# Layer 2: the stores of a head's probabilities move from SyncE's queue to ScalarE's

## The diff under test

The function that issues the two stores of a head's probabilities goes from SyncE's program to ScalarE's, with the same transfers, the same semaphores and the same two waits. ScalarE calls it in the last item of a head, behind that item's exponential and the copy that follows it, ahead of the copies of the turned hidden layer and of the turned band. SyncE keeps the store of the relative terms, their two reads and the read of the band.

```diff
@@ SyncE @@
-                def send_band(k):
-
-                    if k >= SLOTS:
-                        sp.wait_ge(*of_head(band_read, k - SLOTS))
-                    sp.wait_ge(*exp_made.at(NT * (k + 1)))
-                    for rows, cols in windows():
-                        whole = prob[rows, k % 3, :]
-                        band_of_prob = bass.AP(whole.tensor, whole.offset + cols.start,
-                                               [list(whole.ap[0]), [STEP, NT], [1, cols.stop - cols.start]])
-                        sp.dma_start(straight(band_dram, k)[rows, :, cols], band_of_prob).then_inc(band_sent[k % SLOTS].sem, 16)
-
...
                 for turn in range(HN + 2):
                     if turn + LEAD < HN:
                         send_rel(turn + LEAD)
-                    if 0 <= turn - 1 < HN:
-                        send_band(turn - 1)
                     if turn + LEAD - 1 < HN:
                         read_rel(turn + LEAD - 1)
...
@@ ScalarE @@
+                def send_band(k):
+
+                    if k >= SLOTS:
+                        act.wait_ge(*of_head(band_read, k - SLOTS))
+                    act.wait_ge(*exp_made.at(NT * (k + 1)))
+                    for rows, cols in windows():
+                        whole = prob[rows, k % 3, :]
+                        band_of_prob = bass.AP(whole.tensor, whole.offset + cols.start,
+                                               [list(whole.ap[0]), [STEP, NT], [1, cols.stop - cols.start]])
+                        act.dma_start(straight(band_dram, k)[rows, :, cols], band_of_prob).then_inc(band_sent[k % SLOTS].sem, 16)
+
...
                     if 0 <= n - 3 < ITEMS and kept_by_act(n - 3):
                         keep(n - 3)
+                    if n < ITEMS and n % NT == NT - 1:
+                        send_band(n // NT)
                     if n - 1 in HIDDEN_AT:
                         keep_hidden(HIDDEN_AT.index(n - 1))
                     if n % NT == 3 and 0 <= n // NT - LAG < HN:
```

## The program it belongs to

```python
def _L2_attn_ref(x, w_attn, w_proj, embk, embv):
    N_HEAD = 16
    B, T, C = x.shape
    H = N_HEAD
    d = C // H
    qkv = x @ w_attn
    q, k, v = jnp.split(qkv, 3, axis=2)
    ...
    idx = jnp.arange(T)
    rel = jnp.tril(idx[:, None] - idx[None, :])
    rk = embk[rel]
    rv = embv[rel]
    scale = 1.0 / np.sqrt(d).astype(np.float32)
    att = jnp.einsum('bhtd,bhsd->bhts', q, k) * scale + jnp.einsum('bhtd,tsd->bhts', q, rk)
    causal = idx[None, :] <= idx[:, None]
    att = jnp.where(causal[None, None], att, -jnp.inf)
    att = jax.nn.softmax(att, axis=-1)
    y = jnp.einsum('bhts,bhsd->bhtd', att, v) + jnp.einsum('bhts,tsd->bhtd', att, rv)
    y = y.transpose(0, 2, 1, 3).reshape(B, T, C)
    return y @ w_proj
...
    x = x + s * g          # s: attention, g: silu of the feed-forward part
    xn = _layernorm(x, axis=-1)
    s = _L2_attn_ref(xn, L2_attn_w_attn, L2_attn_w_proj, L2_attn_embk, L2_attn_embv)
    g = _silu(_L2_ffn_ref(xn, L2_ffn_w_gate, L2_ffn_w_up, L2_ffn_w_down))
    x = x + s * g
```

## Where the time went without the edit

| | before |
|---|---|
| time, median of 3 | 492.17 us (491.85 to 544.57) |
| the profiled execution's own time | 491.92 us |
| span of the profiled core (core 5) | 489.7 us |
| spans of the 8 cores | 480.1 to 489.7 us |
| granted TensorE clock of the cores | 0.958 to 0.982 |
| PE busy | 421.9 us, 86% |
| VectorE (DVE) busy | 322.4 us, 66% |
| ScalarE (ACT) busy | 264.1 us, 54% |
| heads of layer 2 in the span | about 262 to 352 us |
| ACT busy between 262 and 352 us | 63.1 us |
| DVE busy there | 64.9 us |
| PE busy there | 69.3 us |
| DMA share there, in four stretches | 0.89, 1.05, 0.99, 0.83 |

### One profiled run, no edit

The page is one execution under the profiler, slowest core; times in us unless marked ns, Lnnn a source line. Parts: engine busy times, 40 slices in busy tenths (PEclk is TensorE's granted clock), DMA queues, the critical chain, the costliest instruction groups (busy, mean ns, idle before and its releaser), DMA issues. The chain is left out here.

```text
span 489.7 us, 8591 instructions; the slowest of 8 cores (480.1 to 489.7 us)
## 1 busy us (share of the span) xinstructions
PE 421.9 (86%) x2962; PEld 300.4 (61%) x2962; DVE 322.4 (66%) x806; ACT 264.1 (54%) x663; POOL 70.1 (14%) x138
## 2 busy tenths in 40 slices
PE   3799999999999978987784867769859899999995
PEld 2466757776689467987463545557634566777543
DVE  1589898998865836787665987846534567772116
ACT  3456677686655646663335666877522522215770
POOL 2114325234321102220520000000000000000000
PEclk9999999999999989999787989999989899999998
DMA  5876000000000290000388999999689650000000
GB/s 128 214 201 171 25 21 3 21 23 22 1 23 23 71 242 12 1 1 0 72 207 228 193 218 254 265 254 233 143 218 272 167 85 1 1 1 6 1 0 23
DMA packets 66904, 49.53 MB, mean 101 GB/s; under 512 B 7271, under 2 KB 62619, under 8 KB 66715
## 3 DMA queue, kind: packets, MB, share of 16 engines
q1 hardware_dynamic: 65806, 48.19, 40.1%
q10 hardware_dynamic: 864, 0.79, 0.5%
q0 software_dynamic: 192, 0.01, 0.0%
HBM read 30.81 MB, written 18.09 MB: 100 GB/s over the span
## 5 line engine op out<-in xcount | busy, mean ns | idle before, releaser
L1766 ACT ACTIVATE c_prob<-c_pS,c_low 128x128 f32<-128x128 f32 (+1 forms) x64 | 34.8, 544 | 25.4 <-DVE c_low L1670 25.0
L2267 ACT ACTIVATE d_hid<-d_pX 128x512 f32<-128x512 f32 x32 | 18.9, 599 | 45.5 <-PE d_pX L2337 45.5
L2337 PE MATMUL d_pX<-d_xnT,wup 128*128 128x512 f32 x64 | 33.7, 639 | 2.2 <-ACT d_hid L2267 2.1
L1883 PE MATMUL c_pT<-c_ident,c_prob 128*128 128x128 f32 x160 | 30.3, 290 | 4.0 <-ACT c_probT L1773 3.2
L2348 PE MATMUL d_pX<-d_wdown,d_hid 128*128 128x128 f32 x224 | 29.6, 279 | 0.0
L1026 PE MATMUL a_pG<-a_projected,a_wg 128*128 128x512 f32 x48 | 25.8, 619 | 3.5 <-DVE a_act_in L532 3.5
L2348 PEld LDWEIGHTS d_pX<-d_wdown,d_hid 128*128 128x128 f32 x224 | 27.0, 192 | 1.9 <-issue 1.0
L2286 ACT ACTIVATE d_probT<-d_pX 128x512 f32<-128x512 f32 (+1 forms) x48 | 20.9, 565 | 8.4 <-PE d_pX L2381 5.0
L757 ACT ACTIVATE a_prob<-a_pS,a_low 128x128 f32<-128x128 f32 (+3 forms) x32 | 16.9, 527 | 15.4 <-DVE a_low L544 15.4
L1877 PE MATMUL c_pS<-k_terms,q_terms 128*128 128x128 bf16 (+1 forms) x64 | 20.2, 320 | 5.7 <-ACT c_prob L1766 5.4
L1033 PE MATMUL a_pU<-a_projected,a_wu 128*128 128x512 f32 x48 | 24.7, 597 | 0.1
(11 more groups left out here) (450 smaller groups left out, 1126.0 us busy)
## 6 DMA issues: line engine op xcount, KB each, us to landing
band_dram<-c_prob SPq DMA_DIRECT2D x32, 192.0 KB, 4.9
c_rel<-rel_dram SPq DMA_DIRECT2D x26, 192.0 KB, 5.6
rel_dram<-c_by_place SPq DMA_DIRECT2D x16, 256.0 KB, 5.6
c_band<-band_dram SPq DMA_DIRECT2D x16, 256.0 KB, 5.5
x_all<-x SPq DMA_DIRECT2D x8, 256.0 KB, 6.2
rel_dram<-a_beside SPq DMA_DIRECT2D x8, 256.0 KB, 4.2
ln_rows<-a_ln SPq DMA_DIRECT2D x8, 256.0 KB, 2.4
wup<-L_upT SPq DMA_DIRECT2D x8, 256.0 KB, 6.7
```

The lines of the kernel that those rows point to most:

```text
L1766: act.activation(prob[:, h % 3, at_prob(n):at_prob(n) + k_of(n)], pS[:, n % SB, 0:k_of(n)], ACT.Exp, bias=low[:, n:n + 1], scale=-1.0, acc ...
L1883: last = pe.transpose(pT[:, bank_of["item", n], u * P:(u + 1) * P], prob[:, n // NT % 3, at_prob(n) + u * P:at_prob(n) + (u + 1) * P], ide ...
L2267: act.activation(hid[:, e % 2, c, :], up_bank(n), ACT.Gelu).then_inc(hid_made.sem, 1)
L2337: pe.matmul(up_bank(n), wup[:, e, c * P:(c + 1) * P], xnT[:, :], start=True, stop=True).then_inc(up_ready.sem, 1)
```

## Measured

The edit cost 3.0% of the run time.

| | before | with the change |
|---|---|---|
| time, median | 492.01 us | 514.06 us (507.78 to 520.36) |
| ratio to the kernel before | | 1.0301, 95% interval 1.0239 to 1.0362 (about 506.8 us) |
| the profiled execution's own time | 491.92 us | 508.84 us |
| span of the profiled core | 489.7 us (core 5) | 506.6 us (core 6) |
| spans of the 8 cores | 480.1 to 489.7 us | 500.0 to 506.6 us |

In two of the four executions with the change the cores of one die ran at a lower clock and took longer; every ratio in this document, and every time worked out from one, leaves such executions out. The kernel is 3.0% slower.

The account below looks back on a forecast made before the run. In layer 2's head loop no engine was taken as saturated: ScalarE, VectorE and TensorE pass three score banks round. Costs of 9.5 us (3 + 4 + 2.5) less 4.5 gave +5 us, 492.2 to 497 us, range 490 to 507 us.

Parts of the forecast that it names:

- ScalarE's next instruction stands behind the issue: Layer 2's head loop: two issues per head enter ScalarE's order, adding 16 x 1.3 = about 21 us of ScalarE time.
- ScalarE does no arithmetic while it issues: Taken from layer 2's opening, where a copy stood 3.06 us behind three issues that took 2.99 us.
- the heads in which VectorE quantises absorb it: Ten heads: the fourth exponential waits for VectorE's queue anyway, so ScalarE 1.3 us later costs 0.3 us each, 3 us.
- the three heads with the hidden layer pay the whole issue: Where ScalarE also copies the hidden layer, copies TensorE waits for come later by the whole issue: 4 us.
- the last three heads pay 0.8 us each: End of the head loop: TensorE is short of other work, so 0.8 us each, 2.5 us.
- the earlier relative reads give 4.5 us back: SP issues relative reads about 1.3 us earlier, no longer behind stores; 4.5 of VectorE's 6.8 us wait returns.
- the likeliest case: Whole kernel: 497 us, within 2% of the time before, chance 0.68.
- The rival in which nothing is absorbed: Issues lie wholly on the loop exponential, scores, minimum, exponential: 16 x 1.3 us gives 512.5 us; slower by over 2%, 0.28.

## Looking back

### Why the prediction had the right cost and a third of its size

**The main cause.** ScalarE issues two transfers in 1.25 us, and does so just behind the fourth exponential of a head, ahead of two copies that empty PSUM banks for TensorE. TensorE takes its program in order: the turning of the fourth item waits for the bank of the turned band, and the next scores, the next minimum and the next fourth exponential all stand behind that turning. TensorE's wait for the band's copy rose from 0.3 to 8.5 us (7.8 to 9.4 us over the cores), and VectorE's wait for the scores from 12.5 to 23.6 us. With the stores behind both copies the ratio to the kernel before was 1.0066 in place of 1.0301, which gives back about 11.6 of the 14.8 us lost; with the stores in ScalarE's idle time, behind the next head's third exponential, it was 1.0020 (0.9996 to 1.0043).

**That ScalarE's next instruction stands behind the issue, and that this is the cost: right.** The prediction took this from a copy that had stood 3.06 us behind three issues. Here the band's copy starts 1.53 us behind the start of the copy ahead of it, where it was 0.15 us. With all transfers left on SyncE and a 1.48 us write to scratch in the same place of ScalarE's order, the ratio was 1.0321 (1.0271 to 1.0371), the whole loss of the change. Its words that ScalarE does no arithmetic while it issues go too far: with the stores behind the third exponential, the first issue starts 0.04 us after that exponential, which takes 0.64 us, and runs beside it.

**That the heads in which VectorE quantises absorb it, 0.3 us each, 3 us in all: wrong.** This is the step that failed. The prediction looked at one wait, ScalarE's idle time ahead of the fourth exponential (1.35 us), and took it as room for the whole issue; it put no price on the band's copy, which the issue also holds up and for which TensorE waits. The room is there for an issue that stands right ahead of that wait, as the stores behind the third exponential show. It isn't there for an issue behind the fourth exponential of the head before, in front of that copy. The gaps between the fourth exponentials grew by 5.4 us over heads 5 to 10, 0.9 us each, and by 1.5 us over heads 1 to 4, where no band is copied yet. The delay of the next head's first exponential, which the prediction did follow, is cheap in the late heads: with the stores behind the copies that exponential still came 0.94 us later, and the loop's last five gaps stayed as they were (27.9 us against 27.7); over heads 1 to 10 that kernel lost 3.2 us.

**That the three heads with the hidden layer pay the whole issue, 4 us: too small.** The two with TensorE's long wait alone cost 5.0 us: twice 1.25 us, as long as the issue, and 2.5 us for TensorE's clock, which the prediction left out. Before, TensorE had stood 2.10 us for the hidden layer's copy and then, on 5 of the 8 cores, run both times with a granted clock of 1.00, 2.4 GHz. With the change it stood up to 3.42 us; on the profiled core the stretch behind has a granted clock of 0.59, part of it at 1.2 and part at 2.4 GHz, and 20 matmuls took 1.92 us there in place of 1.06. The clock fell at 12 of the 16 such waits of the 8 cores, against 3 of 16 before. With 12 matmuls that nothing reads put into that wait it fell at none, and the gaps went from 9.45 to 7.81 us. The Trainium skill, "TensorE: Matmul & The Clock Gate", section "Part 1: The HAM clock gate", has the throttled 1.2 GHz as the default state, which activity releases. The trace agrees: the clock fell at idle time and stayed up where matmuls filled it, and each fall costs 1.6 us here.

**That the last three heads pay 0.8 us each, 2.5 us: near, too small.** They grew by 3.7 us, 1.2 us each.

**That the earlier relative reads give 4.5 us back: wrong, and the largest miss in size.** VectorE's wait for them did all but go (0 to 0.4 us a core), but the 6.8 us belonged to the one core profiled before; the waits of the eight cores were 0 to 6.8 us, the median 2.3. The kernel with the stores in idle time has this relief almost in full (0 to 2.8 us of waits a core). Its heads 5 to 10 took 30.1 to 30.2 us against 31.4 before, so about 1 us of gain may be there, but the kernel is no faster than before: 1.0020.

**The sum.** 3 + 4 + 2.5 - 4.5 = +5 us was forecast. The terms measured 7.0 (heads 1 to 10), 5.0 and 3.7 us, with whatever the earlier reads gave already in them: 15.7 us from medians by stretch, 15.3 us for the loop as a whole, 14.8 us in the time. That the time, about 506.8 us, lies inside a range that ended at 507 is luck: its own interval goes from 503.8 to 509.8 us, and the likeliest case, 497 us and within 2%, did not come. The rival in which nothing is absorbed was the nearer of the two, at 512.5 us (its own 16 x 1.3 us is 20.8 us, which makes 513.0).

**That two queues do the transfers differently: no part of it.** The stores landed in 3.3 to 4.3 us, by core, where it was 3.7 to 4.9 us before, and the loss came back in full with the stores on SyncE. The Trainium skill, "DMA: Bandwidth & Descriptors", section "Issuing engines are not separate DMA queues", says that starting transfers from several engines saves only the time that it takes to start them. The runs agree, and show the other side of it: the 1.3 us a head saved on SyncE's queue were worth nothing measurable in the time, and on ScalarE they cost up to 15 us in all, by their place.

### What to carry to other kernels

An idle time of an engine is room only for work that stands right ahead of it in that engine's order; for work put elsewhere, follow first what the instructions behind that place release, above all copies that free PSUM banks for a TensorE that takes its program in order. If a busy engine must issue transfers, put them behind the last thing another engine waits for, in front of its own wait: here the same two stores cost 3.0% ahead of the copies, 0.7% behind them, and 0.2% in the idle time, where the interval still holds none. When a change lengthens a wait of TensorE, price the granted clock behind it too, and take waits for transfers, and falls of the clock, from several cores before counting on them.

### What the runs showed of the hardware

- A DMA issue runs beside ScalarE's arithmetic when the instruction ahead is already going. With the stores behind the copies the issues start at 343.81 us, 0.05 us after a copy that starts at 343.76 and takes 0.60 us; the next exponential starts at 345.18, 1.42 us behind the copy's start where it was 0.48 us before, so only 0.94 us of delay are paid for 1.25 us of issue. With the change the issues start at 358.17 us, 0.07 us ahead of the end of a copy of 0.25 us, and the next copy came 1.38 us later than before.
- TensorE's granted clock fell to its lower level at 3 of 16 idle stretches of 2.1 us, at 12 of 16 of 3.1 to 3.4 us, and at none of 16 of 0.4 to 1.3 us with 12 matmuls ahead of them. A gap with such a fall took 1.6 us more: 8.1 to 8.2 against 6.6 us before, mostly 9.5 against 7.9 us with the change. Which wait is hit differs from core to core of one execution.
